# Attention that starts on the first chunk's keys, with late key and query work moved between engines

### Which function is being tuned?

```python
h = (x - mu) / jnp.sqrt(var + EPS_LN) * ln_w + ln_b
qkv = (h @ qkv_w.T + qkv_b).reshape(B, N, 3, NUM_HEADS, HEAD_DIM)
q, k, v = (jnp.transpose(qkv[:, :, i], (0, 2, 1, 3)) for i in range(3))
q = q / jnp.maximum(jnp.linalg.norm(q, axis=-1, keepdims=True), EPS_NORM)
k = k / jnp.maximum(jnp.linalg.norm(k, axis=-1, keepdims=True), EPS_NORM)
attn = jax.nn.softmax(jnp.einsum('bhqd,bhkd->bhqk', q, k) * HEAD_DIM ** 0.5, axis=-1)
...
logits = xf @ gate_w + gate_b
top_l, top_i = jax.lax.top_k(logits, K)
```

### Which lines change?

Attention's first scores need only the keys of chunk 0. The keys of chunk 1 are no longer turned on TensorE but by four DMA transposes, and tile 4 waits for them. The exponential table is loaded earlier. The late norms are no longer square roots on ScalarE and a reciprocal on VectorE, but twelve instructions on VectorE (Newton steps on 128x256), placed ahead of the routing work. The four late splits (a scaling, a copy and a subtraction each) go from VectorE to GpSimd, between its two sets of additions to `BASE`; the high halves of chunk 1's queries go from ScalarE to GpSimd. The first evacuation stands ahead of the mask's prefix, and the wait for `BASE` is moved from `positions` to `slot_hots`.

```diff
-        KSs = [KS, carve(RB, 17408, 1024, F16).rearrange("p (n w d) -> p n w d", w=4, d=HD)]
-        QSs = [QS, carve(RB, 18432, 1024, F16).rearrange("p (n w d) -> p n w d", w=4, d=HD)]
...
+        KSs, QSs = [KS, late_k[1]], [QS, late_q[1]]
...
-            sp.wait_ge(s["hi_q"], EARLY)
+            sp.wait_ge(s["hi_k"], EARLY)
+            sp.wait_ge(s["lo_k"], EARLY)
+            turn_by_dma(KT[:, :, BLK:2 * BLK], KSs[1], "keys_turned")
             sp.wait_ge(s["lo_q"], EARLY)
             turn_by_dma(QT[:, :, BLK:2 * BLK], QSs[1], "queries_turned")
...
-                if c == EARLY - 1:
+                qs = QSs[c % 2]
+                twice = qa.unsqueeze(2).to_broadcast([P, CH * HEADS, 2, HD])
+                if c == 0:
+                    pool.wait_ge(s["hi_q"], 1)
+                else:
                     late_squares(NC - 1)
-                pool.wait_ge(s["hi_q"], c + 1)
-                qs = QSs[c % 2]
-                g.tensor_tensor(qs[:, :, 2:4, :], qa.unsqueeze(2).to_broadcast([P, CH * HEADS, 2, HD]), qs[:, :, 0:2, :],
+                    pool.wait_ge(s["qn_ready"], c + 1)
+                    link(g.tensor_copy(qs[:, :, 0:2, :], twice))
+                g.tensor_tensor(qs[:, :, 2:4, :], twice, qs[:, :, 0:2, :],
                                 ALU.subtract).then_inc(s["lo_q"], 1)
...
+            def late_split(c, si):
+
+                n = CH * HEADS
+                parts = {1: (late_k[c - EARLY], slice(0, 4, 2), slice(1, 4, 2)), 0: (late_q[c - EARLY], slice(0, 2), slice(2, 4))}
+                dst, hi, lo = parts[si]
+                if c == NC - 1:
+                    pool.wait_ge(s["keys_turned" if si else "queries_turned"], 16 * CH)
+                x = QKA[:, si, CH * c:CH * c + CH, :].rearrange("p t (h d) -> p (t h) d", d=HD)
+                inv = NL[:, c - EARLY, 64 * si:64 * si + 64].unsqueeze(2).to_broadcast([P, n, HD])
+                link(g.tensor_tensor(x, x, inv, ALU.mult))
+                x2 = x.unsqueeze(2).to_broadcast([P, n, 2, HD])
+                link(g.tensor_copy(dst[:, :, hi, :], x2))
+                g.tensor_tensor(dst[:, :, lo, :], x2, dst[:, :, hi, :], ALU.subtract).then_inc(s["late_split"], 1)
+
+            pool.wait_ge(s["late_scale"], 1)
+            for c in range(EARLY, NC):
+                late_split(c, 1)
+                late_split(c, 0)
...
+            a.activation(LEAD[:], EPS[:], ACT.Exp)
             value_rows(2)
             gate_cols(3)
             value_rows(3)
             high_keys(1)
+            queries_cols()
             for i, (dst, bank, n) in enumerate(((WT[:, 4:8].rearrange("p j n -> p (j n)"), 4, 512), (COL[:, 0:18], 5, 18))):
                 act.wait_ge(s["wt_ps"], i + 3)
                 a.activation(dst, ps[bank][:, 0:n], ACT.Copy).then_inc(s["wt_sb"], 1)
-            high_queries(1)
-            queries_cols()
-            act.wait_ge(s["late_sq"], NC - EARLY)
-            a.activation(NL[:], NL[:], ACT.Sqrt).then_inc(s["late_std"], 1)
-            act.wait_ge(s["wt_sb"], 4)
-            a.activation(WDEC[:], DECAY, ACT.Exp).then_inc(s["decay_exp"], 1)
...
-                    if n == PBUF - 1 and h == 0:
-                        act.wait_ge(s["queries_turned"], QUERIES_TURNED)
+                    if n == 2 and h == 0:
+                        act.wait_ge(s["late_sq"], NC - EARLY)
...
             projected(3)
+            keys_cols(0)
+            low_keys(1)
             late_sums(2)
-            low_keys(1)
-            keys_cols(0)
             late_sums(3)
-            keys_cols(1)
+
+            def newton(dst, x, y, step):
+
+                link(v.tensor_scalar(y.bitcast(U32), x.bitcast(U32), 1, None, ALU.logical_shift_right))
+                link(v.tensor_scalar(y.bitcast(I32), y.bitcast(I32), -1.0, 1597463007.0, ALU.mult, ALU.add))
+                for i in range(3):
+                    link(v.scalar_tensor_tensor(step, y, -0.5, y, ALU.mult, ALU.mult))
+                    link(v.tensor_tensor(step, step, x, ALU.mult))
+                    last = v.scalar_tensor_tensor(y if i < 2 else dst, step, 1.5, y, ALU.add, ALU.mult)
+                    if i < 2:
+                        link(last)
+                return last
 
             def late_lengths():
-                dve.wait_ge(s["late_std"], 1)
-                link(v.tensor_scalar(NL[:], NL[:], NORM_EPS, None, ALU.max))
-                link(v.reciprocal(NL[:], NL[:]))
-
-            def late_split(c, si):
-
-                n = CH * HEADS
-                parts = {1: (late_k[c - EARLY], slice(0, 4, 2), slice(1, 4, 2)), 0: (late_q[c - EARLY], slice(0, 2), slice(2, 4))}
-                dst, hi, lo = parts[si]
-                x = QKA[:, si, CH * c:CH * c + CH, :].rearrange("p t (h d) -> p (t h) d", d=HD)
-                inv = NL[:, c - EARLY, 64 * si:64 * si + 64].unsqueeze(2).to_broadcast([P, n, HD])
-                link(v.tensor_tensor(x, x, inv, ALU.mult))
-                x2 = x.unsqueeze(2).to_broadcast([P, n, 2, HD])
-                link(v.tensor_copy(dst[:, :, hi, :], x2))
-                v.tensor_tensor(dst[:, :, lo, :], x2, dst[:, :, hi, :], ALU.subtract).then_inc(s["late_split"], 1)
+                dve.wait_ge(s["late_sq"], NC - EARLY)
+                flat = NL[:].rearrange("p c n -> p (c n)")
+                sums, roots, steps = (TMP[:, 256 * i:256 * i + 256] for i in range(3))
+                link(v.tensor_scalar(sums, flat, NORM_EPS * NORM_EPS, None, ALU.max))
+                newton(flat, sums, roots, steps).then_inc(s["late_scale"], 1)
+                dve.wait_ge(s["late_scale"], 1)
+
+            late_lengths()
...
-            dve.wait_ge(s["kt_sb"], EARLY)
+            dve.wait_ge(s["kt_sb"], 1)
...
             link(v.tensor_tensor(MH[:], EQ[:, 0], EQ[:, 1], ALU.add))
             link(v.tensor_tensor(MH[:], MH[:], EQ[:, 2], ALU.add))
+            evacuate(0)
...
-                dve.wait_ge(s["base_done"], 2 * NC)
...
+                dve.wait_ge(s["base_done"], NC)
...
-            late_lengths()
             for n in range(TILES):
                 g, st = divmod(n, KT_TILES)
                 G, step = moe_step(n)
-                if st == 0 and g:
+                if st == 0 and g > 1:
                     evacuate(g - 1)
-                if n == 7:
-                    late_split(2, 1)
-                if n == 8:
-                    late_split(2, 0)
...
-                if n == 18:
-                    late_split(3, 1)
-                    late_split(3, 0)
...
-            pe.wait_ge(s["hi_k"], 2)
-            pe.wait_ge(s["lo_k"], 2)
-            pe.wait_ge(s["kt_sb"], 1)
-            turn_halves(KSs[1], 0, "kt_ps")
-            warm(6, 16)
...
+                if half == 2 * CH:
+                    pe.wait_ge(s["keys_turned"], 16 * CH)
...
-            pe.wait_ge(s["kt_sb"], EARLY)
+            pe.wait_ge(s["kt_sb"], 1)
```

More of the change, by code:

```diff
@@ L310, in build @@
             var_ready std_ready xn_ready hvar_ready hstd_ready hscale_ready hn_ready w1_in wt_ps wt_sb xnt_ps xnt_sb hnt_ps ht_sb qkv_ps qkv_sb v_ps v_sb lg_ps lg_sb
-            sq_ready nq_ready ns_ready inv_ready kn_ready qn_ready hi_k hi_q lo_k lo_q kt_ps qt_ps kt_sb qt_sb late_in late_sq late_std late_split queries_turned late_turned
+            sq_ready nq_ready ns_ready inv_ready kn_ready qn_ready hi_k hi_q lo_k lo_q kt_ps qt_ps kt_sb qt_sb late_in late_sq late_scale late_split keys_turned queries_turned late_turned
             qk_ready exp_done av_done a_evac ep_ps ep_used top_ready gexp_ready mask_ready count_ready count_used slots_ready
@@ L824, in _ @@
                 exps(n, DOWN.get(n - 1))
+                if n == 0:
+                    act.wait_ge(s["wt_sb"], 4)
+                    a.activation(WDEC[:], DECAY, ACT.Exp).then_inc(s["decay_exp"], 1)
                 if n == 6:
@@ L1152, in inverse_root @@
                 link(v.tensor_scalar(VN[:], MV[:, 0:CH, 1], LN_EPS, None, ALU.add))
[L1153 to L1158, removed]
+                link(newton(RS[:, 0:CH], VN[:], YN[:], TN[:]))
             def attention_rows(c):
```

### What does the profiler show before the change?

The page is one execution under the profiler, slowest core; times in us unless marked ns, Lnnn a source line. Parts: engine busy times, 40 slices in busy tenths (PEclk is TensorE's granted clock), DMA queues, the critical chain, the costliest instruction groups (busy, mean ns, idle before and its releaser), DMA issues.

```text
span 474.0 us, 11635 instructions
## 1 busy us (share of the span) xinstructions
PE 429.8 (91%) x4478; PEld 243.5 (51%) x4480; DVE 289.5 (61%) x795; ACT 369.3 (78%) x503; POOL 169.2 (36%) x166
## 2 busy tenths in 40 slices
PE   6996989999899999999999989999998779889893
PEld 6885233433454645546455434444344567776573
DVE  5799988814335334343252222367768999969946
ACT  2866999996788797887978989999993577778221
POOL 4059200030230320303200016777720677605771
PEclk9798799999999999999999989999999999999988
DMA  6302032179478788797880534222210366732122
GB/s 164 90 2 46 1 46 46 29 160 366 149 209 289 252 279 242 205 309 235 284 235 32 194 113 133 52 73 70 55 47 1 107 172 180 142 54 63 51 73 77
DMA packets 61424, 63.15 MB, mean 133 GB/s; under 512 B 16109, under 2 KB 42250, under 8 KB 61370
## 3 DMA queue, kind: packets, MB, share of 16 engines
q1 hardware_dynamic: 56644, 53.36, 36.7%
q0 software_dynamic: 4320, 8.86, 9.1%
q10 hardware_dynamic: 406, 0.20, 0.1%
HBM read 52.74 MB, written 7.01 MB: 126 GB/s over the span
## 4 chain that ended last, share of the span: by engine, by line
PE 41%; ACT 21%; DVE 19%; issue 10%; DMA 6%; POOL 3%; POOLq 0%; DVEq 0%; ACTq 0%
PE bank L1646 14%; ACT region_b L695 13%; PE scores L1632 6%; DMA region_b<-xn_rows,slot_token 4%; PE scores L1704 4%; PE scores L1692 3%; ACT xn L701 3%; PE bank L1714 2%; POOL region_b L538 2%; ACT L695 2%; PE bank L2009 2%; ACT L701 2%; PE bank L1669 2%; DVE region_a L1332 1%; PE scores L1999 1%
## 5 line engine op out<-in xcount | busy, mean ns | idle before, releaser
L695 ACT ACTIVATE region_b<-scores 128x1024 f32<-128x1024 f32 x256 | 241.2, 1053 | 35.1 <-PE scores L1632 34.2
L1646 PE MATMUL bank<-region_b 128*16 128x256 f32 x2048 | 138.6, 387 | 2.1 <-DVE av_out L990 1.9
L519 POOL DMA_INDIRECT region_a<-xn_rows,slot_token x32 | 32.5, 1014 | 154.7 <-DVE h_rows L1088 103.6
L1632 PE MATMUL scores<-region_b 32*128 32x512 f16 x512 | 71.8, 392 | 10.0 <-ACT region_b L695 6.9
L1646 PEld LDWEIGHTS bank<-region_b 128*16 128x16 f32 x2048 | 46.9, 96 | 58.7 <-issue 32.4
L1632 PEld LDWEIGHTS scores<-region_b 32*128 32x128 f16 x512 | 18.7, 91 | 69.7 <-ACT region_b L695 44.6
L538 POOL DMA_INDIRECT region_b<-xn_rows,slot_token x31 | 35.0, 1128 | 30.1 <-DVE slot_token L1281 21.0
L1088 DVE COPY h_rows<-scores 128x512 f32<-128x512 f32 x32 | 22.1, 692 | 24.7 <-PE scores L1692 24.7
L1104 DVE TENSOR_TENSOR slots_io<-bank,region_a 128x512 f32<-128x512 f32 x8 | 5.5, 692 | 51.1 <-PE bank L1714 51.1
L1692 PE MATMUL scores<-region_a,slots_io 128*64 128x512 f32 x128 | 32.8, 610 | 0.2
L1714 PE MATMUL bank<-region_a,xn 128*64 128x128 f32 x512 | 32.4, 280 | 0.4 <-issue 0.4
(11 more groups left out here) (315 smaller groups left out, 680.1 us busy)
## 6 DMA issues: line engine op xcount, KB each, us to landing
region_a<-in_L_ffn_w SPq DMA_DIRECT2D x64, 512.0 KB, 6.0
region_b<-in_L_ffn_W SPq DMA_DIRECT2D x31, 128.0 KB, 2.3
region_a<-in_L_ffn_b SPq DMA_DIRECT2D x17, 128.0 KB, 2.7
slot_out<-slots_io SPq DMA_DIRECT2D x8, 256.0 KB, 8.2
y_out<-region_b SPq DMA_DIRECT2D x7, 256.0 KB, 2.7
region_a<-in_L_attn_x SPq DMA_DIRECT2D x4, 256.0 KB, 4.4
xn_rows<-xn SPq DMA_DIRECT2D x1, 1024.0 KB, 5.1
region_a<-in_L_ffn_W SPq DMA_DIRECT2D x1, 1024.0 KB, 6.0
```

The costliest lines, as they stand in the source:

```text
L519: g.indirect_dma_start(ring_in[m % RING], None, xn_rows, bass.IndirectOffsetOnAxis(IDX[:, m:m + 1], 0), bounds_check=T - 1, oob_is_err=Tru ...
L695: a.activation(PR[:, n % PBUF, 2 * h:2 * h + 2, :], S[:, 2 * pair:2 * pair + 2, :], ACT.Exp, scale=SCALE).then_inc(s["exp_done"], 1)
L1632: last = mm(S[:, 2 * PAIR_OF[half] + j % 2], KT[head, hg, keys], QT[head, hg, BLK * c:BLK * c + BLK], start=True, stop=True)
L1646: last = mm(AV[32 * j:32 * j + VW, cols], VA[:, tile, HG * (g % NHG) + j, :], PR[:, st % PBUF, j, cols], start=(st == 0 and half == 0), st ...
```

### How long did it take before?

| what | before |
|---|---|
| median of 3 runs (lowest, highest) | 476.34 us (475.45, 477.72) |
| profiled execution | 475.74 us, span 474.0 us |
| busy: TensorE, ScalarE, VectorE, GpSimd | 429.8, 369.3, 289.5, 169.2 us |
| first exponential of attention starts | 44.76 us |
| VectorE busy, 40 to 90 us | 9.48, 9.20, 8.98, 8.58, 9.90 of each 10 us |
| GpSimd busy, 40 to 90 us | 9.92, 0.58, 0, 0, 0 of each 10 us |

### What did the forecast say?

ScalarE's exponentials bound the kernel up to the expert network, except where VectorE's routing holds TensorE at the counts. Counts 12 us later, about 0.5 back: 476.3 + 11.5 = 488; stated 487 us, range 471 to 491.

### Did it help?

The edit cost 2.6% of the run time.

The changed kernel takes 487.69 us (median of 4 runs, 487.30 to 488.41) against 475.89 us: the ratio is 1.0255, 95% interval 1.0226 to 1.0283. It is slower by 11.8 us. The span of the profiled execution is 486.1 us against 474.0.

The account below looks back on a forecast made before the run.

Parts of the forecast that it names:

- VectorE would get about one instruction in between two of GpSimd's: Norms and routing: GpSimd works without a break from 38 to about 77 us, and VectorE's two-operand instructions alternate with its own.
- The first exponential: Start of attention: exponentials can start near 38.4 us instead of 44.76, a gain of 6.3 us.
- the end of the Newton steps: VectorE's late norms, ahead of the routing: they end near 50.5 us rather than 45.
- the top gates: VectorE's routing: they come near 57 us, where ScalarE has finished tile 6 at about 51.5.
- the first counts: After one-hots, mask and prefix, 21 instructions alternating with GpSimd's: they come near 81 us instead of 68.97.
- the 39 exponentials behind them: ScalarE's exponentials behind the first counts: they start near 82 us instead of 69.72, 12 us later.
- The head start: The 6.3 us gained by the earlier first exponential, forecast to be gone at the top gates, near 57 us.
- GpSimd's end: GpSimd's four additions twice and twelve split instructions, the splits some 20 us, last until about 77 us.
- Behind the counts nothing is lost, 0.5 back: After the first counts: no loss, and VectorE's late splits and a wait fall away, about 0.5 us back.
- The wait for the first expert shifts: Behind the counts: this wait falls away, part of the about 0.5 us back.
- The pace of 0.93 us an exponential: Up to the expert network: ScalarE's exponentials set the pace where routing does not hold TensorE at the counts.
- The forecast's strongest rival: Routing: GpSimd leaves VectorE enough room, counts come at about 64 us, 5 to 6 us stay gained; chance of faster 0.34.

### Why was the prediction right about the loss, and which term missed?

**The main cause.** The change lost 11.8 us (487.7 against 475.9) because it puts some 21 us of element work on GpSimd exactly where VectorE does the routing that TensorE waits for (searches, one-hots, the mask and its prefix), and the two engines' instructions exclude each other. With the split instructions kept in place but cut to one of 64 groups, the kernel took 477.8 us: 9.9 of the 11.8 us. In a kernel whose splits wait until the routing mask is done, 484.4 us, sixteen more GpSimd additions beside the norms and the routing, for which nothing there waits, brought the time to 494.1 us.

**How it works.** The forecast's step that VectorE would get about one instruction in between two of GpSimd's held. The trace gives the price: an addition of 64 elements takes 0.20 us alone and 1.06, 2.01 or 1.2 us beside a GpSimd copy, subtraction or addition, until that one ends. A chain of short dependent instructions suffers most, as it asks for the way in anew each time. Not every instruction is touched: the sixteen top-8 searches took 2.12 us beside GpSimd's splits and 2.13 where GpSimd was idle. The Trainium skill's page "SBUF — State Buffer", under "Who interferes with whom", gives the rule: a VectorE instruction with two SBUF inputs contends with a GpSimd instruction that reads SBUF, one with at most one SBUF input does not outside the two-port modes, and the shared pair of ports is an exclusive lock, held by whoever issues first. By that rule the one-hots and the prefix would wait and the searches would not, and the trace agrees (7.03 against 3.50 us, 10.02 against 3.36, 2.12 against 2.13).

**Steps that held.** The first exponential was forecast at 38.4 us and came at 38.00; the end of the Newton steps (VectorE's twelve instructions for the late norms) at 50.5 and 50.17; the top gates at 57 and 55.8; the first counts (TensorE's matmuls over the routing mask and its prefix, which stand in the loop) at 81 and 80.27; the 39 exponentials behind them at 82 and 81.48. The head start of 6.8 us was therefore real. The forecast had it gone at the top gates, behind tile 6; in fact ScalarE waited 2.8 us there, tile 7 still started 2.1 us ahead of the kernel before (55.99 us against 58.13), and the rest went at tile 12, which waited 5.8 us because VectorE copied the first eight tiles' sums late. Of the Newton steps' 9.6 us, 5.1 are their own length (they took that where GpSimd was idle) and 4.5 are sharing; the one-hots, mask sums and prefix give 12.7 more (20.95 us against 8.24 with GpSimd idle). GpSimd's end was forecast at about 77 us and came at 76.1, in part by luck: the splits' own length is 17.0 us and not the estimated 20 (an undisturbed split took 4.24 us), but sharing stretched them to 21.0, and GpSimd did not work without a break, as it stood 3.6 us until the Newton steps were done. The forecast counted 21 routing instructions that alternate with GpSimd's; the trace has 20.

**The term that missed.** "Behind the counts nothing is lost, 0.5 back" was wrong in both directions. ScalarE's 39 exponentials took 37.30 us instead of 36.12, 1.2 us lost. Some 0.8 of it lies in the first two tiles, since TensorE came out of its stop at the lower clock level: a tile's value products took 1.91 us at a granted clock of 0.50 and 1.06 us at 0.96, and the tiles started 2.38 and 2.12 us apart instead of some 1.85. Another 0.28 us is a wait at 95.3 us, by the second copy of the sums. The wait for the first expert shifts (the expert network's biases, turned on TensorE) did not fall away either: ScalarE idled 0.52 us at that place in both kernels. What came back was 0.7 us, in the landing of the second round's gathered rows (3.73 us against 4.46). So this stretch lost 0.5 us where the forecast had 0.5 back. That the loss and the gain in it nearly cancel is luck, and it is why the total stayed near. The terms as given add up to 487.8 us; the stated forecast of 487 lay 0.8 below them without a reason given, and 487.69 was measured.

The pace of 0.93 us an exponential also failed for tiles 4 to 6: they started 2.39 us apart, at a granted clock of 0.55 between 40 and 50 us. Ahead of tile 4 TensorE also waited 1.25 us for the keys that the change turns by DMA, and ScalarE 0.80 us for TensorE. Tile 6 thus ended at 53.0 us where the forecast had 51.5. This cost nothing, because the top gates came later still.

**The other side.** The forecast's strongest rival, that GpSimd leaves VectorE room and the kernel takes 471 us, did not happen. With the splits held until the mask was done, only 3.3 us came back, because they then met VectorE's work on the slots (which rows each expert takes) and its second copy of the sums, and ScalarE idled 5.6 us there. With the Newton steps also moved behind the mask sums, tile 13 started 1.7 us ahead of the kernel before and the time was 479.8 us. So ordering alone, with the splits still on GpSimd, wins back 7.9 us. With the splits on VectorE again, two of them ahead of the counts as before, it was 480.7 us: GpSimd's additions to the base then ran beside the one-hots, which took 6.67 us instead of 3.50. With those two splits put behind the work on the slots the counts came at 67.05 us, but four splits in a row made two waits of over 5 us further on, and the time was 485.2 us. Whether an order exists that keeps the head start to the end was not settled; none of the runs got under the kernel before.

### What carries over to other kernels?

GpSimd is not a free second VectorE: before element work is moved there, look at what VectorE does in that stretch and whether it has two operands in SBUF or is a copy or a scaling within SBUF (one of 128x48 took 2.02 us instead of 0.19 beside GpSimd); if so, count the two engines' times one behind the other. A move that frees a busy engine on paper can lengthen its critical chain, and shifting the moved work later only picks another victim unless that stretch of VectorE is off the path or reads PSUM (VectorE's copy of sums from PSUM took 0.69 us in the middle of a GpSimd scaling, as it did alone). Starting a loop earlier is worth what its first wait on another engine leaves of it: here ScalarE ran to tile 6 and stood there.

### What was not expected of the hardware?

The exclusion works both ways, and long instructions pay too: GpSimd's four second additions to the base took 4.93 us where VectorE did short work and 7.91 us beside the one-hots. Cut to one of 64 groups, the three instructions of a split took 0.20 to 0.22 us each, and VectorE's one-hots behind them were then at their short 3.50 us. After a stop of several microseconds TensorE's value products ran at little more than half their pace for two tiles (1.91 and 1.86 us against 1.06), so that the stop at the counts cost some 0.8 us more than its idle time.
